# Windowed attention on eight cores: the layer norm's deviation moved to ScalarE, the input loads to GpSimd

## The chip, the cores and the metric

The kernel runs on all eight cores of one Trainium2 chip. Each core works on its own eighth of the batch, 1,024 images, and no data passes between cores. A run's time is that of the slowest core, in device microseconds (us). The engines of a core are called as in the profile: PE is TensorE (PEld its weight loads), DVE is VectorE, ACT is ScalarE, POOL is GpSimd, and SP is SyncE, which here only issues DMAs.

## What is computed

The input is 8192 images of 9 x 9 pixels and 64 channels. The steps, cut from the reference:

```python
x = x + layer(_gn(x))              # group norm: 32 groups of 2 channels, over all pixels of an image
# layer:
qkv = einsum('bhwc,oc->bhwo', x, w_qkv)           # 3 x 64 outputs
win = 16 overlapping 3 x 3 windows, stride 2      # 4 heads of 16 channels
attn = softmax(q @ k.T * 0.25 + bias)             # 9 x 9 per window and head
out = attn @ v                                    # added back into a 9 x 9 canvas
h1 = einsum('bhwc,oc->bhwo', canvas, w1) + b1     # 64 -> 32 channels
h1 = (h1 - mean) * rsqrt(var + 1e-05) * ln_g + ln_b    # layer norm over the 32 channels of a pixel
h1 = gelu(h1)
return einsum('bhwc,oc->bhwo', h1, w2) + b2       # 32 -> 64 channels
```

All data is float32.

## The kernel before

A core works in NSTEP = 64 steps of 16 images. On each engine a Python function `iteration(t)` writes out, by hand, what that engine does in iteration t, and every stage of a step has a lag: images loaded and normalised in iteration t, projected one iteration later (LAG_PROJ), scored and put through softmax at lag 2, their weights turned and applied to V at lag 3 (and 4), written to a scratch in HBM and read back as a canvas at lag 5, the hidden layer with its norm at lag 6 (LAG_HID) and the output at lag 8 (LAG_OUT). So one iteration holds parts of nine steps. The images are split into two halves, j = 0 and j = 1, and most stages come twice an iteration. Nothing reorders the work at run time: each engine takes its instructions in the order written, and semaphores tie them together. Iterations in which a GELU runs are called even here (t even, from 8 on), the others odd.

On PE an iteration is four rounds, r = 0 to 3. Round 0 turns weights (L761), scores half 0 (L744), transposes the input (L702), projects V (L726) and computes the hidden layer (`hidden`, L798); round 1 turns weights, projects Q and K of half 0 (L712), computes the output (L823, two matmuls), the variance (L805); round 2 is again weights, scores, input and V, now of half 1; round 3 has the Q and K of half 1, one output matmul, and `spread_rstd` (L812). Each round ends with `attend` (L775).

The stages that the text speaks of:

- **The layer norm.** The mean is taken out by centred weights. ACT copies the hidden values out of PSUM with the bias added (`copy_hid`, L473: `hid`, 128 rows = 4 image groups x 32 channels, 324 columns). POOL squares them (`square_hid`, L365). PE multiplies the squares, as weights, with a matrix of 128 x 4 that averages 32 rows, which leaves the variance with pixels on 108 partitions and 12 columns (`variance`, L805). DVE adds 1e-5 (`pixel_var`, L638), POOL raises to the power -0.5 (`pixel_rstd`, L369) and copies each value 32 times (`widen_rstd`, L376), PE transposes this back to 128 rows of 324 columns in PSUM (`spread_rstd`, L812), and DVE multiplies `hid` by it (`scale_hid`, L645), at the end of its iteration and ahead of `sum_canvas` (L628), for which the next iteration's `hidden` on PE waits. ACT applies GELU (`gelu`, L487).
- **Softmax.** DVE moves the scores out of PSUM with the bias (`shift`: L599), takes the maximum (L602) and subtracts it (L609, two instructions with two inputs in SBUF each); ACT takes the exponential (L449); DVE sums and inverts (`invert`: L616, L619); POOL multiplies (`weigh`, L355, four instructions for each half). 
- **The residual.** POOL adds b2 to the input (`add_b2`, L387, one instruction of 768 columns); DVE adds the output matmuls (`add_y`, L653).
- **ACT's copies.** `copy_v` (L433) ends what `project_qk` (L712) waits for, `copy_k` (L443) what the next `project_v` waits for, since K and V share a bank of PSUM. `copy_q` is L422, `copy_w` L456, `copy_av` L463.
- **Table sets.** ACT holds the functions of one table set at a time. GELU and the exponential are in different sets, so GELU runs for two steps at once in every second iteration, with a load (ACT_TABLE_LOAD) ahead of it and one ahead of the next exponential. Copies need no particular set.
- **Input loads.** ACT issues three DMAs of 108 KB for step t + 2 in each iteration (`load_x`, L480), between the last `copy_w` and the exponential of half 1. The load's rows are 256 bytes long, 432 of them in a DMA. A ring of four buffers (XRING) holds the input.
- `keep_awake` (L830) gives PE matmuls whose result nobody reads, in the first and the last iterations only.

## Time and profile before

| | before |
|---|---|
| time, median of 3 runs | 1159.04 us (1155.49 to 1159.21) |
| the profiled execution's own time | 1154.39 us |
| its span, first to last instruction of the slowest core | 1152.1 us |
| spans of the eight cores | 1140.5 to 1152.1 us |
| granted TensorE clock, mean of each core | 0.987 to 0.995 of full speed |
| busy share of PE, DVE, ACT, POOL | 91%, 84%, 75%, 77% |
| loads of a table set on ACT | 1.28 us each, 60 in the trace |

The profiled execution lies 4.6 us under the median, and 1.1 us under the fastest of the three runs. Busy shares are means over the whole span; all four engines are busy most of the time, and none is busy throughout. An engine's time that is not busy is either a wait for another engine, or time in which its queue issues DMAs (rows with a q behind the engine's name).

### The profile page before, as it was taken

How to read it: one execution, taken by the hardware profiler on the slowest of the kernel's cores; microseconds unless marked ns; L12 is line 12 of the kernel's file. 1: busy time of each engine (PE TensorE's matmuls, PEld its weight loads, DVE VectorE, ACT ScalarE, POOL GpSimd, SP SyncE). 2: the span in 40 equal slices, each digit the busy share in tenths (PEclk: the TensorE clock that was granted, in tenths of full speed). 3: DMA queues.
4: the chain of work that ended last, by engine and by line, in shares of the span. 5: the costliest groups of instructions: out<-in, count | busy, mean ns of one | idle time of the engine just before them, and what ended most of it. 6: DMA issues, size and time to landing. Idle time of an engine off the chain costs nothing.

```text
span 1152.0 us, 54421 instructions; the slowest of 8 cores (1140.5 to 1152.1 us)
## 1 busy us (share of the span) xinstructions
PE 1042.8 (91%) x21790; PEld 876.6 (76%) x21790; DVE 963.3 (84%) x2891; ACT 866.5 (75%) x1726; POOL 886.2 (77%) x1163
## 2 busy tenths in 40 slices
PE   8988988999999999999898999899999999999977
PEld 7777877777877777777777777777778777777765
DVE  6988888888889888988888888888988988888732
ACT  4877787787788887778777778778778887877730
POOL 4768778778877877887877887887787787788632
PEclk9999999999999999999999999999999999999997
DMA  3577677778778777877777877777877777786662
GB/s 83 133 178 199 177 190 202 192 193 208 204 198 203 196 195 203 204 198 188 210 178 197 209 192 183 212 197 193 211 194 194 206 203 195 194 213 181 183 165 78
DMA packets 278509, 216.96 MB, mean 188 GB/s; under 512 B 107506, under 2 KB 242162, under 8 KB 278260
## 3 DMA queue, kind: packets, MB, share of 16 engines
q1 hardware_dynamic: 193012, 192.25, 63.1%
q10 hardware_dynamic: 85248, 21.24, 8.4%
q8 instruction: 174, 2.85, 1.1%
q14 instruction: 75, 0.61, 0.2%
HBM read 93.07 MB, written 82.58 MB: 152 GB/s over the span
## 4 chain that ended last, share of the span: by engine, by line
PE 41%; DVE 21%; issue 11%; SPq 10%; ACT 8%; DMA 4%; ACTq 3%; POOL 0%; DVEq 0%
PE ps L775 7%; PE ps L761 6%; PE ps L712 6%; PE ps L744 6%; DVE prob L609 5%; PE ps L823 5%; SPq L249 4%; ACTq L480 3%; PE ps L798 3%; DMA turned<-flat 3%; DVE canvas L628 3%; SPq L259 3%; PE ps L726 3%; PE ps L805 2%; DVE top L602 2%
## 5 line engine op out<-in xcount | busy, mean ns | idle before, releaser
L355 POOL TENSOR_TENSOR wgt<-prob,total 128x144 f32<-128x144 f32 x512 | 254.0, 527 | 4.4 <-DVE total L619 4.4
L443 ACT ACTIVATE kmask<-ps 32x360 f32<-32x360 f32 x512 | 236.2, 461 | 15.7 <-PE ps L712 11.2
L775 PE MATMUL ps<-turned,vd 128*32 128x72 f32 x8192 | 198.7, 236 | 38.1 <-DMA turned<-flat 36.0
L775 PEld LDWEIGHTS ps<-turned,vd 128*32 128x32 f32 x8192 | 161.6, 147 | 63.9 <-DMA turned<-flat 44.8
L609 DVE TENSOR_TENSOR prob<-score,top 128x288 f32<-128x288 f32 x256 | 186.0, 766 | 4.4
L712 PE MATMUL ps<-xn,wqk_s 128*128 128x360 f32 x512 | 178.4, 471 | 8.4 <-ACT vnat L433 8.0
L329 POOL TENSOR_TENSOR gn_rstd<-gn_var,minus_half 128x4 f32<-128x4 f32 x128 | 129.6, 1012 | 63.8 <-DVE gn_var L586 55.1
L449 ACT ACTIVATE prob<-prob 128x576 f32<-128x576 f32 x128 | 88.0, 687 | 113.5 <-issue 66.3
L365 POOL TENSOR_TENSOR hid_sq<-hid 128x324 f32<-128x324 f32 x64 | 54.4, 850 | 151.4 <-ACT hid L473 151.4
L761 PE MATMUL ps<-cst,wgt 128*128 128x128 f32 x1024 | 168.4, 287 | 0.5 <-ACT flat L456 0.5
L422 ACT ACTIVATE qbd<-ps,cst 128x480 f32<-128x480 f32 x256 | 159.2, 677 | 3.2
L369 POOL TENSOR_TENSOR ln_rstd<-ln_var,minus_half 108x12 f32<-108x12 f32 x64 | 145.3, 2270 | 11.9 <-DVE ln_var L638 11.8
L726 PE MATMUL ps<-wv_s,xn 128*90 128x128 f32 x1024 | 136.1, 276 | 6.8 <-ACT kmask L443 5.3
L744 PE MATMUL ps<-kmask,qbd 128*30 128x60 f32 x8192 | 141.8, 222 | 0.0
L339 POOL TENSOR_TENSOR xn<-xc,gn_rstd 128x180 f32<-128x180 f32 x256 | 127.0, 517 | 17.3 <-issue 0.4
L744 PEld LDWEIGHTS ps<-kmask,qbd 128*30 128x30 f32 x8192 | 121.3, 109 | 21.8 <-issue 21.6
L599 DVE TENSOR_TENSOR score<-ps,bias_s 128x480 f32<-128x480 f32 x128 | 83.2, 650 | 62.8 <-PE ps L744 62.7
L653 DVE TENSOR_TENSOR xres<-ps,xres 108x512 f32<-108x512 f32 (+1 forms) x128 | 70.5, 551 | 71.9 <-PE ps L823 71.9
L387 POOL TENSOR_TENSOR xres<-xin,b_row 108x768 f32<-108x768 f32 x64 | 129.8, 2027 | 0.0
L726 PEld LDWEIGHTS ps<-wv_s,xn 128*90 128x90 f32 x1024 | 117.1, 160 | 12.7 <-issue 11.9
L463 ACT ACTIVATE att<-ps 128x288 f32<-128x288 f32 x256 | 104.3, 407 | 29.0 <-PE ps L775 22.1
L761 PEld LDWEIGHTS ps<-cst,wgt 128*128 128x128 f32 x1024 | 108.0, 141 | 19.7 <-issue 0.8
(52 smaller groups left out, 1809.9 us busy)
## 6 DMA issues: line engine op xcount, KB each, us to landing
turned<-flat SPq DMA_DIRECT2D x512, 72.0 KB, 3.7
o_scr<-att SPq DMA_DIRECT2D x128, 288.0 KB, 4.7
canvas<-o_scr SPq DMA_DIRECT2D x64, 576.0 KB, 5.4
vd<-v_scr SPq DMA_DIRECT2D x512, 64.0 KB, 2.8
v_scr<-vnat SPq DMA_DIRECT2D x64, 360.0 KB, 3.9
xin<-in_x ACTq DMA_DIRECT2D x192, 108.0 KB
out_y<-xres SPq DMA_DIRECT2D x64, 324.0 KB
cst<-in_consts SPq DMA_DIRECT2D x1, 131.0 KB, 2.8
```

The lines of the kernel that those rows point to most:

```text
L329: nc.gpsimd.tensor_tensor(gn_rstd[:, at], gn_var[:, at], minus_half[:, 0:4], ALU.pow).then_inc(gn_rstd_ready[j], 1)
L355: ins = nc.gpsimd.tensor_tensor(view(wgt[j], 0, P, w * PAIRS * P + hh * KEYS + 2 * w, (BLOCK, 16), (5, 3), (1, 3)), view(prob[j], 0, P, hh ...
L369: nc.gpsimd.tensor_tensor(ln_rstd[0:PART, :], ln_var[0:PART, :], minus_half[0:PART, 0:PARTS * 4], ALU.pow).then_inc(ln_rstd_ready, 1)
L387: nc.gpsimd.tensor_tensor(view(xres[s % RING], 0, XROWS, 0, (C, XPARTS), (XPARTS * C, 4), (1, C)), view(xin[s % XRING], 0, XROWS, 0, (4 * ...
L422: ins = nc.scalar.activation(view(qbd[j], 0, P, h * UNIT, (8 * UNIT, 8), (2 * UNIT, 4), (1, UNIT)), view(ps, 0, P, QB, (GP // 2, 8), (10, ...
L443: ins = nc.scalar.activation(kmask[j][n * 32:n * 32 + 32, n * QCOLS:(n + 1) * QCOLS], ps[n * 32:n * 32 + 32, KB:KB + QCOLS], ACT.Copy)
L609: ins = nc.vector.tensor_tensor(view(prob[j], 0, P, w * NT, (18, 32), (3, 3), (1, 3)), view(score[j], 0, P, 2 * w, (UNIT, 32), (5, 3), (1, ...
L712: ins = nc.tensor.matmul(ps[:, to:to + QCOLS], wqk_s[:, n * P:(n + 1) * P], xn[s % 2][:, j * QCOLS:(j + 1) * QCOLS], start=True, stop=True)
L726: ins = nc.tensor.matmul(view(ps, 0, GP, VK + kk * 4 * C + rr * 4, (VREST // 2, 2 * HD), (1, 4)), xn[s % 2][:, at:at + GP], wv_s[:, :], st ...
L744: ins = nc.tensor.matmul(view(ps, 32 * a, 2 * UNIT, to, (8 * UNIT, 2), (1, 2 * UNIT)), qbd[j][:, at:at + 2 * UNIT], view(kmask[j], 0, P, k ...
L761: ins = nc.tensor.transpose(ps[:, to:to + P], wgt[r // 2][:, at:at + P], order[w])
L775: ins = nc.tensor.matmul(view(ps, 64 * e + 32 * hp, 32, OB + a * 4 * NT, (16 * NT, 2), (1, 4 * NT)), view(vd[s % VRING], 0, P, at, (VREST, ...
```

## The change

ScalarE computes the deviation: `pixel_rstd` is now on ACT and takes, on all 128 rows and 324 columns, the natural logarithm of the variance in PSUM plus 1e-5 (`ln_eps`), and then exp(-0.5 x) of that in place, in SBUF. It stands behind the exponential of half 0 and ahead of `copy_k` of half 0. The variance matmul has the averaging matrix (now 128 x 128) as its weights and the 324 columns of squares moving, so each pixel's variance already stands on all 32 rows of its group. `pixel_var` on DVE, `pixel_rstd` and `widen_rstd` on POOL and `spread_rstd` on PE are gone, and `scale_hid` reads both inputs from SBUF. The `keep_awake` matmuls that stood ahead of `spread_rstd` stand ahead of `variance`.

The table sets are loaded by hand: GELU's ahead of it, and one that has the logarithm, the exponential and the copies directly behind it. The input loads are issued by POOL, between `add_b2` and the group norm of half 1; the first two come behind POOL's memsets.

```diff
@@ -96,18 +96,17 @@
         hid_sq = sb("hid_sq", HCOLS)
         hid_sc = [sb(f"hid_sc{q}", HCOLS) for q in range(2)]
         act_hid = [sb(f"act_hid{q}", HCOLS) for q in range(2)]
-        ln_var = sb("ln_var", PARTS * 4)
-        ln_rstd = sb("ln_rstd", PARTS * 4)
-        ln_wide = sb("ln_wide", PARTS * P)
+        ln_rstd = sb("ln_rstd", HCOLS)
+        ln_eps = sb("ln_eps", 1)
 
         ident = sb("ident", P)
-        minus_half = sb("minus_half", PARTS * 4)
+        minus_half = sb("minus_half", PAIRS)
         wqk_s = sb("wqk_s", 2 * P)
         wv_s = sb("wv_s", P)
         cst = sb("cst", consts.shape[1])
-        blocks = cst[:, 0:4]
-        order = [cst[:, 4 + w * P:4 + (w + 1) * P] for w in range(2)]
-        head_scale = [cst[:, 4 + 2 * P + h:5 + 2 * P + h] for h in range(2)]
+        blocks = cst[:, 0:P]
+        order = [cst[:, (1 + w) * P:(2 + w) * P] for w in range(2)]
+        head_scale = [cst[:, 3 * P + h:3 * P + h + 1] for h in range(2)]
         bias_s = sb("bias_s", UNIT)
         w1_s = sb("w1_s", HID)
         w1_sum = sb("w1_sum", 1)
@@ -312,6 +308,13 @@
 
         @block.gpsimd
         def _(pool):
+            def load_x(s):
+                slot = s % XRING
+
+                after(pool, biased, s - XRING + 1)
+                for n in range(XPARTS):
+                    nc.gpsimd.dma_start(view(xin[slot], 0, XROWS, n * 4 * C, (C, 4), (1, C)), x_v[s][n]).then_inc(x_in[slot], 16)
+
             nc.gpsimd.memset(ident[:, :], 0.0).then_inc(ident_ready, 1)
             pool.wait_ge(ident_ready, 1)
             nc.gpsimd.affine_select(out=ident[:, :], in_=ident[:, :], compare_op=ALU.not_equal, fill=1.0,
@@ -319,9 +322,12 @@
             nc.gpsimd.memset(minus_half[:, :], -0.5).then_inc(halves_ready, 1)
             nc.gpsimd.memset(w1_bd[:, :], 0.0).then_inc(w1_zero, 1)
             nc.gpsimd.memset(nought[:, :], 0.0).then_inc(halves_ready, 1)
+            nc.gpsimd.memset(ln_eps[:, :], 1e-5).then_inc(halves_ready, 1)
             for j in range(2):
                 nc.gpsimd.memset(kmask[j][:, :], 0.0).then_inc(k_zero, 1)
-            pool.wait_ge(halves_ready, 2)
+            load_x(0)
+            load_x(1)
+            pool.wait_ge(halves_ready, 3)
 
             def group_rstd(s, j):
                 pool.wait_ge(gn_var_ready[j], s + 1)
@@ -364,19 +370,6 @@
                 after(pool, var_done, s)
                 nc.gpsimd.tensor_tensor(hid_sq[:, :], hid[:, :], hid[:, :], ALU.mult).then_inc(hid_squared, 1)
 
-            def pixel_rstd(s):
-                pool.wait_ge(ln_var_ready, s + 1)
-                nc.gpsimd.tensor_tensor(ln_rstd[0:PART, :], ln_var[0:PART, :], minus_half[0:PART, 0:PARTS * 4],
-                                        ALU.pow).then_inc(ln_rstd_ready, 1)
-
-            def widen_rstd(s):
-
-                pool.wait_ge(ln_rstd_ready, s + 1)
-                after(pool, ln_spread, s)
-                nc.gpsimd.tensor_tensor(view(ln_wide, 0, PART, 0, (HID, PARTS * 4), (1, HID)),
-                                        view(ln_rstd, 0, PART, 0, (1, PARTS * 4), (0, HID)),
-                                        view(nought, 0, PART, 0, (0, PARTS * 4), (0, HID)), ALU.add).then_inc(ln_wide_ready, 1)
-
             def add_b2(s):
 
                 if s == 0:
@@ -394,13 +387,12 @@
                 if runs(t):
                     group_rstd(t, 0)
                     normalise(t, 0)
-                if runs(t - LAG_HID):
-                    pixel_rstd(t - LAG_HID)
-                    widen_rstd(t - LAG_HID)
                 if runs(t - LAG_SCORE):
                     weigh(t - LAG_SCORE, 0)
                 if runs(t - LAG_PROJ):
                     add_b2(t - LAG_PROJ)
+                if runs(t + 2):
+                    load_x(t + 2)
                 if runs(t):
                     group_rstd(t, 1)
                     normalise(t, 1)
@@ -472,12 +464,13 @@
                 after(act, hid_squared, s)
                 nc.scalar.activation(hid[:, :], ps[:, HB:HB + HCOLS], ACT.Identity, bias=b1_mid[:, :]).then_inc(hid_copied, 1)
 
-            def load_x(s):
-                slot = s % XRING
-
-                after(act, biased, s - XRING + 1)
-                for n in range(XPARTS):
-                    nc.scalar.dma_start(view(xin[slot], 0, XROWS, n * 4 * C, (C, 4), (1, C)), x_v[s][n]).then_inc(x_in[slot], 16)
+            def pixel_rstd(s):
+                act.wait_ge(var_done, s + 1)
+
+                after(act, ln_scaled, s)
+                nc.scalar.activation(ln_rstd[:, :], ps[:, HB:HB + HCOLS], ACT.Ln, bias=ln_eps[:, :]).then_inc(ln_logged, 1)
+                act.wait_ge(ln_logged, s + 1)
+                nc.scalar.activation(ln_rstd[:, :], ln_rstd[:, :], ACT.Exp, scale=-0.5).then_inc(ln_rstd_ready, 1)
 
             def gelu(s):
                 q = s % 2
@@ -494,11 +487,12 @@
                     copy_w(t - LAG_TURN, 0)
 
                 for s in leaving(t):
-                    if s >= NSTEP - 2:
+                    if s >= NSTEP - 2 or s % 2 == 0:
+                        nc.scalar.preload_act_table_set("gelu_and_others")
                         gelu(s)
-                    elif s % 2 == 0:
-                        gelu(s)
-                        gelu(s + 1)
+                        if s < NSTEP - 2:
+                            gelu(s + 1)
+                        nc.scalar.preload_act_table_set("natural_log_exp_and_others")
                 if runs(t - LAG_PROJ):
                     copy_v(t - LAG_PROJ, 0)
                 if runs(t - LAG_HID):
@@ -509,6 +503,8 @@
                     copy_w(t - LAG_TURN, 1)
                 if runs(t - LAG_SCORE):
                     exponential(t - LAG_SCORE, 0)
+                if runs(t - LAG_HID):
+                    pixel_rstd(t - LAG_HID)
                 if runs(t - LAG_PROJ):
                     copy_k(t - LAG_PROJ, 0)
                     copy_q(t - LAG_PROJ, 0)
@@ -522,8 +518,6 @@
                     copy_av(t - LAG_TURN - 1, 3)
                 if runs(t - LAG_TURN):
                     copy_w(t - LAG_TURN, 3)
-                if runs(t + 2):
-                    load_x(t + 2)
                 if runs(t - LAG_SCORE):
                     exponential(t - LAG_SCORE, 1)
                 if runs(t - LAG_PROJ):
@@ -531,9 +525,8 @@
                     copy_q(t - LAG_PROJ, 1)
 
 
-            load_x(0)
-            load_x(1)
-            act.wait_ge(halves_ready, 2)
+            act.wait_ge(halves_ready, 3)
+            nc.scalar.preload_act_table_set("natural_log_exp_and_others")
             for j in range(2):
                 nc.scalar.activation(turned[j][:, :], view(nought, 0, P, 0, (0, BLOCKS * 2 * TCOLS)), ACT.Copy).then_inc(turned_zero, 1)
             whole(iteration)
@@ -633,16 +626,11 @@
                 dve.wait_ge(columns_summed, s + 1)
                 add(GRID, 2 * KI, (KJ, 2), (WINS, 8), (1, WINS - GRID)).then_inc(canvas_summed, 1)
 
-            def pixel_var(s):
-                dve.wait_ge(var_done, s + 1)
-                nc.vector.tensor_scalar(ln_var[0:PART, :], ps[0:PART, VAR_AT:VAR_AT + PARTS * 4], 1e-5, None,
-                                        ALU.add).then_inc(ln_var_ready, 1)
-
             def scale_hid(s):
-                dve.wait_ge(ln_spread, s + 1)
+                dve.wait_ge(ln_rstd_ready, s + 1)
 
                 after(dve, gelu_done, s - 1)
-                nc.vector.tensor_tensor(hid_sc[s % 2][:, :], hid[:, :], ps[:, HB:HB + HCOLS], ALU.mult).then_inc(ln_scaled, 1)
+                nc.vector.tensor_tensor(hid_sc[s % 2][:, :], hid[:, :], ln_rstd[:, :], ALU.mult).then_inc(ln_scaled, 1)
 
             def add_y(s, u):
 
@@ -665,8 +653,6 @@
                     centre(t, 0)
                 for s in leaving(t)[:1]:
                     add_y(s, 0)
-                if runs(t - LAG_HID):
-                    pixel_var(t - LAG_HID)
                 if runs(t - LAG_SCORE):
                     invert(t - LAG_SCORE, 0)
                     shift(t - LAG_SCORE, 1)
@@ -801,17 +787,7 @@
 
             def variance(s):
                 pe.wait_ge(hid_squared, s + 1)
-                for n in range(PARTS):
-                    ins = nc.tensor.matmul(ps[0:PART, VAR_AT + 4 * n:VAR_AT + 4 * n + 4], hid_sq[:, n * PART:(n + 1) * PART],
-                                           blocks, start=True, stop=True)
-                ins.then_inc(var_done, 1)
-
-            def spread_rstd(s):
-                pe.wait_ge(ln_wide_ready, s + 1)
-                for n in range(PARTS):
-                    ins = nc.tensor.transpose(ps[:, HB + n * PART:HB + (n + 1) * PART], ln_wide[0:PART, n * P:(n + 1) * P],
-                                              ident[0:PART, 0:PART])
-                ins.then_inc(ln_spread, 1)
+                nc.tensor.matmul(ps[:, HB:HB + HCOLS], blocks, hid_sq[:, :], start=True, stop=True).then_inc(var_done, 1)
 
             def output(s, u):
 
@@ -855,13 +831,11 @@
                         for s in leaving(t)[:1]:
                             output(s, j)
                         if r == 1 and runs(t - LAG_HID):
+                            keep_awake(BEFORE_SPREAD, t - NSTEP, XT)
                             variance(t - LAG_HID)
                         for s in leaving(t)[1:] if r == 3 else []:
                             output(s, 0)
                             output(s, 1)
-                        if r == 3 and runs(t - LAG_HID):
-                            keep_awake(BEFORE_SPREAD, t - NSTEP, XT)
-                            spread_rstd(t - LAG_HID)
                     late = t - LAG_TURN - (r < ATTEND)
                     if runs(late):
                         keep_awake(BEFORE_ATTEND, t - NSTEP, XT)
@@ -906,7 +880,7 @@
 
 
     row = np.arange(P)
-    blocks = (row[:, None] // HID == np.arange(4)[None, :]) / HID
+    blocks = (row[:, None] // HID == row[None, :] // HID) / HID
     consts = [blocks]
```

ACT's order in an even iteration before, from the exponential's predecessor in the iteration before it (act_hid is GELU's output, vnat that of `copy_v`, prob the exponential's):

```order
L463 ACTIVATE att<-ps 128x9x2x16
L456 ACTIVATE flat<-ps 128x288
L487 ACT_TABLE_LOAD
L487 ACTIVATE act_hid<-hid_sc,lnb,lng 128x324 x2
L433 ACTIVATE vnat<-ps 90x64x8
L473 ACTIVATE hid<-ps,b_mid 128x324
L463 ACTIVATE att<-ps 128x9x2x16
L456 ACTIVATE flat<-ps 128x288
L449 ACT_TABLE_LOAD
L449 ACTIVATE prob<-prob 128x576
L443 ACTIVATE kmask<-ps 32x360 x4
L422 ACTIVATE qbd<-ps,cst 128x32x15 x2
```

The same place in the changed kernel:

```order
L455 ACTIVATE att<-ps 128x9x2x16
L448 ACTIVATE flat<-ps 128x288
L491 ACT_TABLE_LOAD
L480 ACTIVATE act_hid<-hid_sc,lnb,lng 128x324 x2
L495 ACT_TABLE_LOAD
L425 ACTIVATE vnat<-ps 90x64x8
L465 ACTIVATE hid<-ps,b_mid 128x324
L455 ACTIVATE att<-ps 128x9x2x16
L448 ACTIVATE flat<-ps 128x288
L441 ACTIVATE prob<-prob 128x576
L471 ACTIVATE ln_rstd<-ps,ln_eps 128x324
L473 ACTIVATE ln_rstd<-ln_rstd 128x324
```

The second table load has moved ahead of `copy_v` and `copy_hid`, and two activations stand between the exponential and `copy_k`. On POOL, an iteration before (wgt is `weigh`, xres `add_b2`):

```order
L365 TENSOR_TENSOR hid_sq<-hid 128x324
L329 TENSOR_TENSOR gn_rstd<-gn_var,minus_half 128x4
L339 TENSOR_TENSOR xn<-xc,gn_rstd 128x4x45 x2
L369 TENSOR_TENSOR ln_rstd<-ln_var,minus_half 108x12
L376 TENSOR_TENSOR ln_wide<-ln_rstd,nought 108x384
L355 TENSOR_TENSOR wgt<-prob,total 128x16x3x3 x4
L387 TENSOR_TENSOR xres<-xin,b_row 108x3x4x64
L329 TENSOR_TENSOR gn_rstd<-gn_var,minus_half 128x4
```

And in the changed kernel:

```order
L371 TENSOR_TENSOR hid_sq<-hid 128x324
L335 TENSOR_TENSOR gn_rstd<-gn_var,minus_half 128x4
L345 TENSOR_TENSOR xn<-xc,gn_rstd 128x4x45 x2
L361 TENSOR_TENSOR wgt<-prob,total 128x16x3x3 x4
L380 TENSOR_TENSOR xres<-xin,b_row 108x3x4x64
L316 DMA xin<-in_x 108x4x64 x3
L335 TENSOR_TENSOR gn_rstd<-gn_var,minus_half 128x4
```

The two instructions ahead of `weigh` of half 0 are gone, and three DMAs stand behind `add_b2`.

## Rows read from the trace of the kernel before

**Rows 1.** 20 steps: length; PE, PEld, DVE, ACT, POOL busy us (instructions); clock, DMA share, GB/s.
```profile
390.00:728.00 338.00, 311.40 (x6729) 260.85 (x6729) 298.71 (x898) 267.43 (x536) 275.04 (x358) 1.00 0.77 199
```

**Rows 2.** Timeline of PE: start, us, line, operation, count, idle before and its releaser.
```profile
559.77 1.07 PE L798 MATMUL ps<-canvas,w_bd 128*64 128x128 f32 x20 [1.04 <-DVE canvas L628]
...
562.30 1.45 PE L712 MATMUL ps<-xn,wqk_s 128*128 128x360 f32 x4 [0.18 <-ACT vnat L433]
...
576.67 1.07 PE L798 MATMUL ps<-canvas,w_bd 128*64 128x128 f32 x20 [0.45 <-DVE canvas L628]
...
578.88 1.38 PE L712 MATMUL ps<-xn,wqk_s 128*128 128x360 f32 x4
580.10 1.03 PE L823 MATMUL ps<-w_s,act_hid 128*108 128x256 f32 x4
...
582.83 1.09 PE L744 MATMUL ps<-kmask,qbd 128*30 128x60 f32 x64
...
593.56 1.07 PE L798 MATMUL ps<-canvas,w_bd 128*64 128x128 f32 x20 [0.86 <-DVE canvas L628]
...
596.48 1.45 PE L712 MATMUL ps<-xn,wqk_s 128*128 128x360 f32 x4 [0.56 <-ACT vnat L433]
```

**Rows 3.** Timeline of DVE, same columns.
```profile
582.62 0.55 DVE L619 RECIPROCAL total<-total 128x64 f32<-128x64 f32 x1
...
585.53 2.36 DVE L609 TENSOR_TENSOR prob<-score,top 128x288 f32<-128x288 f32 x2
...
589.22 0.39 DVE L586 TENSOR_SCALAR gn_var<-gn_ag 128x4 f32<-128x4 f32 x1
```

**Rows 4.** Timeline of POOL, same columns.
```profile
582.53 2.26 POOL L369 TENSOR_TENSOR ln_rstd<-ln_var,minus_half 108x12 f32<-108x12 f32 x1
584.87 0.83 POOL L376 TENSOR_TENSOR ln_wide<-ln_rstd,nought 108x384 f32<-108x384 f32 x1
585.65 1.93 POOL L355 TENSOR_TENSOR wgt<-prob,total 128x144 f32<-128x144 f32 x4
587.53 2.05 POOL L387 TENSOR_TENSOR xres<-xin,b_row 108x768 f32<-108x768 f32 x1
...
596.83 0.72 POOL L365 TENSOR_TENSOR hid_sq<-hid 128x324 f32<-128x324 f32 x1 [3.00 <-ACT hid L473]
```

**Rows 5.** One line, L609 on DVE: duration ns min/median/max.
```profile
L609 DVE TENSOR_TENSOR prob<-score,top x256: 441/618/1767, 28.1 to 1092.9; 128x288 f32<-128x288 f32 x128
```

**Rows 6.** Timeline of ACT, same columns as PE's.
```profile
580.30 1.89 ACT L443 ACTIVATE kmask<-ps 32x360 f32<-32x360 f32 x4 [0.23 <-PE ps L712]
582.22 1.24 ACT L422 ACTIVATE qbd<-ps,cst 128x480 f32<-128x480 f32 x2
...
589.00 0.71 ACT L449 ACTIVATE prob<-prob 128x576 f32<-128x576 f32 x1 [2.05 <-issue]
...
593.35 1.28 ACT L487 ACT_TABLE_LOAD   x1
594.64 1.22 ACT L487 ACTIVATE act_hid<-hid_sc,lnb,lng 128x324 f32<-128x324 f32 x2
595.77 0.57 ACT L433 ACTIVATE vnat<-ps 90x512 f32<-90x512 f32 x1
```

**Rows 7.** Groups by line: busy us, mean ns of one, idle before them.
```profile
L473 ACT ACTIVATE hid<-ps,b_mid 128x324 f32<-128x324 f32 x64 | 33.7, 526 | 30.9 <-PE ps L798 30.9
...
L805 PE MATMUL ps<-cst,hid_sq 128*108 128x4 f32 x384 | 41.9, 227 | 0.4 <-POOL hid_sq L365 0.3
...
L812 PE MATMUL ps<-ident,ln_wide 108*128 108x108 f32 x192 | 28.4, 255 | 1.8 <-POOL ln_wide L376 1.8
```

**Rows 8.** One line, L480, the input loads' issues: duration ns min/median/max.
```profile
L480 ACTq DMA_DIRECT2D xin<-in_x x192: 307/711/1537, 0.7 to 1029.2; - x192
```

**Rows 9.** Timeline of the start.
```profile
1.58 2.53 POOL L323 MEMSET kmask<- 128x1440 f32 x2
...
9.95 0.63 DVE L569 BATCH_NORM_STATS2 gn_st<-ps 128x6 f32<-128x81 f32 x4
```

5 lines of the change are left out of this document (1 added, 4 removed).

## The prediction

> **What bounds the kernel now.** I read the busy times of a steady stretch first, then the timelines of PE, DVE, POOL and ACT over two iterations. In 338 us, which are 20 iterations of 16.9 us, PE is busy 311, DVE 299, POOL 275 and ACT 267 [rows 1]: no engine is full, so what ties them together counts. The hidden layer starts at 559.77, 576.67 and 593.56 [rows 2], 16.90 and 16.89 apart, though in the even iterations Q and K start late: 2.53 and 2.92 us behind it (562.30, 596.48), against 2.21 in the odd one (578.88). So that wait, for ACT's copy of V, costs nothing yet. Something else keeps the beat.
>
> I read it from DVE and POOL. The two subtractions of half 1 (L609) take 2.36 us in the odd iteration [rows 3], though one alone can take 0.44 and has taken up to 1.77 [rows 5]: they stretch when POOL works. POOL's pow ends at 584.79, its widening at 585.70, `weigh` of half 0 at 587.58 [rows 4], and the subtractions end at 587.89, 0.31 later. I take it that they get through only as POOL's instructions let them. Then POOL's chain (variance to the power, widening, `weigh`), its release of DVE, and DVE's rest up to `sum_canvas`, 5.67 us (587.89 to 593.56), set the beat.
>
> The Trainium skill's page "SBUF — State Buffer" (section "Who interferes with whom") says that a DVE instruction with two inputs in SBUF contends with a GpSimd instruction that reads SBUF. The trace agrees: the same subtraction takes 0.44 or up to 1.77 us [rows 5]. It also speaks against this change: `scale_hid` now has two such inputs.
>
> **POOL.** The pow and the widening go: 2.26 + 0.83 = 3.1 us. But `weigh` can't move up by that, since it also waits for `invert` of half 0, which ends at 583.17 [rows 3], and 0.08 sooner without `pixel_var`: 583.1. With 1.93 us it ends at 585.05, `add_b2` with 2.05 [rows 4] at 587.1. The subtractions are ready at 585.53, with a variance product of the same length: now behind `add_b2`, an instruction they wait out. Then 587.1 + 2 x 0.44 = 587.95, against 587.89. What is late next is `add_b2`, and nothing is gained in the odd iteration. Behind it `gn_var` (L586) took 0.39 us while `add_b2` ran [rows 3] and should save 0.2; `scale_hid` can lose from 0 to one POOL instruction of about 0.5, I take 0.2. Together nothing: 16.9 us.
>
> **ACT, the odd iteration into the even one.** The exponential of half 1 now starts at 589.00, after 2.05 us in which ACT's queue issues the input loads [rows 6]. Without them it starts when the subtractions end, 587.95: 1.05 us sooner, of which I keep 1.0, because K's copy also waits for PE, which comes later in this round (below). From there ACT works without a pause up to the copy of V, 595.77 + 0.57 = 596.34 [rows 6]. The second table load, 1.28 us, is new in this stretch. So V's copy ends 1.28 - 1.0 = 0.28 later.
>
> The excess over 2.21 us was 0.32 and 0.71, mean 0.51; it becomes about 0.8. Before, POOL's chain hid it. Now `weigh` starts from `invert`, hence from the output product behind Q and K (580.10 + 1.03 = 581.13 [rows 2], 2.04 before `invert` ends), so this wait is part of the beat. An even iteration takes 16.9 + 0.8 us. That is the main term.
>
> The skill's page "ScalarE: Activation LUTs" (section "What ACT_TABLE_LOAD costs") gives 1283 ns for the load and some 1380 ns of drain behind it. By the page the moved load would cost 1.38 us more. The rows show the load, but GELU starts 0.01 us behind its end (593.35 + 1.28, 594.64 [rows 6]), so the measurement decides.
>
> **ACT's two new activations.** A copy of the same 128 x 324 from PSUM takes 526 ns [rows 7]; two make about 1.05 us an iteration. They wait for the variance, so ACT holds K's and Q's copies, two copies for attention and V's second copy behind them. K's copy started at 580.30 [rows 6]; now the variance ends at 581.13 + 0.7 = 581.8 and the two activations at 582.9. With 1.89 for K and 1.24 for Q [rows 6] these end at 584.8 and 586.0, 2.6 us later than before. PE ends the scores at 583.92 [rows 2], transposes the input, and then waits for K in `project_v` some 0.5 us and for the copy behind Q in `attend` as much again, about 1.1 us in all. PE has cover: it stands idle 0.45 to 1.04 us ahead of the next hidden layer [rows 2], and loses `spread_rstd`, 28.4 / 64 = 0.44 us [rows 7]; together 0.9 to 1.5. I cost it at nothing; if the cover is gone, some 0.2 us an iteration, 12 us in all, which is in the range.
>
> **PE's variance.** Six passes of four columns cost 41.9 / 64 = 0.65 us [rows 7]. Instead there are two passes of 324 columns; two of the four of 360 that take 1.38 to 1.45 us make 0.7 at most. Nothing. Its bounds: 0.1 us either way.
>
> **The input loads on POOL.** No row shows a DMA issued by POOL. The nearest below: the quickest issue of these on ACT, 0.31 us, median 0.71 [rows 8]. Above: POOL's longest instruction, 2.26 us [rows 4], as if issuing were software of that size. The room: 275.04 / 20 = 13.75 us busy [rows 1], less 3.1, leaves 6.2 of 16.9, of which small gaps take 0.6, so 5.6 us, or 1.87 for each of three DMAs. I take 1.0, nearer to ACT's row; behind the DMAs only the group norm and `weigh` of half 1 wait, and POOL stands idle up to 3.00 us ahead of the next squares [rows 4]. By the upper end three take 6.8 us, 1.2 too many.
>
> **Start and end.** The first loads come behind POOL's memsets (end at 4.11) instead of at 0.7, with 3 x 1.0 us each; DVE's first statistics start at 9.95 now, behind its own memsets [rows 9]. From 0 to 4 us; I take 2. At the end the last step's norm loses pow, widening and spread (3.5 us) and gains two activations (1.05) and a table load ahead of GELU (1.28), but PE's output matmuls and keep_awake stand in the same stretch. I take 0.5 us saved, from 0 to 3.
>
> **The sum.** GELU runs for two steps in every second iteration from the 8th to the 64th: 28 pairs x 0.8 us = 22.4. With 2 and -0.5: 24 us. The profiled execution's own time is 1154.4 (span 1152.1 and 2.3 around it), so 1178; the median lies 4.6 higher, and by it the sum is 1183. I forecast 1180. Its own range, with w, the wait, from 0.4 to 1.2 us and the bounds above: 1168 to 1196.
>
> **Rivals.**
>
> *The stall goes after all (faster).* `weigh` ends at 585.05 and the subtractions are ready at 585.53. If the order turns, through a `weigh` 0.5 us late or because DVE is let in between, they wait for one instruction of `weigh` (1.93 / 4 = 0.48) and not for `add_b2`: about 1.4 us instead of 2.4, 1.0 less in each iteration. A pair then takes 33.8 + 0.8 - 2.0 = 32.6, 1.2 less than now: 28 pairs give -34, and 1157 + 2 - 34 = 1125. For it: ACT and POOL both have more room than before, DVE needs only 14.9 us an iteration [rows 1]. Against it: both ends hang on the same output product, so the half microsecond between them stays.
>
> *POOL becomes the bound (slower).* It decides from 1.87 us a DMA upwards. At 2.26 us each iteration takes 1.2 us more: 64 x 1.2 = 77, 1157 + 77 = 1234. For it: 432 pieces of 256 bytes in each DMA. Against it: ACT's queue does the same in 0.71.
>
> The page "SBUF — State Buffer" (section "SBUF: two separate sides") adds that DVE's 2-port operations keep GpSimd from writing descriptors. No run here shows it so far; it would only raise this case's chance.
>
> *Nothing changes.* ACT gains the full 2.05 us of the loads, because the subtractions end sooner in the odd iteration: V's copy is 0.8 us earlier and the even wait goes. The beat stays 16.9 us by `add_b2`: 1157 to 1160.
>
> **How the numbers follow.** Forecast 0.48, stall gone 0.28, POOL the bound 0.12, no change 0.12. A measurement of this kernel can tell about 0.3% from no change. Faster: 0.28 and 0.02 of the last, 0.30. Same: 0.10. Slower: 0.60. The range reaches to 1118 for most of the first rival and to 1230 for part of the second; left out are about 0.08 below and 0.08 above.
>
> **What would show it.** Right: hidden layers 16.9 us apart in odd and 17.7 in even iterations; L609 of half 1 still above 2 us, ending right behind `add_b2`; PE waiting about 0.8 us for L433's copy in even iterations; POOL's DMAs under 1.8 us each; ACT's copy of V directly behind a table load. Wrong: L609 at 0.5 us; an even distance without the wait; POOL without idle time ahead of the squares. PE's clock should stay at 1.00 in the stretch [rows 1]; if it falls, all this is beside the point.

## The result and the profile after

The changed kernel takes 1194.88 us, median of 4 runs (1194.68 to 1194.95); the kernel before, beside it on the same chip, 1157.26 (1155.06 to 1159.21). The ratio is 1.0335, 95% interval 1.0315 to 1.0355: slower by 38 us. The forecast was 1180 us, its sum 24 us over the kernel before. One run of "second load later" (1169.70 us) and one of "matmuls in the wait" (1202.25 us, the one that was profiled) lie over 1.5% above the fastest run of the same kernel and are left out of the medians and ratios below.

The page of the changed kernel: span, busy time by engine, one of the DMA queues, the loads' issues, the subtractions (L602, before L609), and POOL's squares (L371).

```profile
span 1193.0 us, 53469 instructions; the slowest of 8 cores (1185.2 to 1193.0 us)
PE 1048.6 (88%) x21342; PEld 840.9 (70%) x21342; DVE 931.1 (78%) x2827; ACT 934.2 (78%) x1861; POOL 838.5 (70%) x1228
...
q0 software_dynamic: 12288, 21.36, 7.5%
...
L371 POOL TENSOR_TENSOR hid_sq<-hid 128x324 f32<-128x324 f32 x64 | 53.4, 835 | 199.5 <-ACT hid L465 199.5
...
L602 DVE TENSOR_TENSOR prob<-score,top 128x288 f32<-128x288 f32 x256 | 166.0, 688 | 4.4
...
L316 POOL DMA_DIRECT2D xin<-in_x x192 | 160.0, 837 | 0.1
```

PE's work is nearly the same, DVE and POOL have less, ACT more. Only ACT's share has grown (78%, before 75%), and it is still idle for a fifth of the span: the time went into waits. Twenty iterations of the changed kernel answer to [rows 1]:

```profile
565.10:915.00 349.90, 313.33 (x6602) 249.77 (x6602) 287.78 (x881) 288.41 (x581) 261.77 (x381) 1.00 0.74 193
```

That is 17.5 us an iteration against 16.9, with PE busy for 15.7 of it (before 15.6) and DVE 14.4 (14.9). PE's waits of before and after, summed over the span (us in total, times, longest), first of the kernel before:

```profile
PE ps L798 <- DVE canvas L628: 51.0, 58, 2.0
PE ps L775 <- DMA turned<-flat: 24.7, 28, 5.3
PE ps L712 <- ACT vnat L433: 9.2, 24, 1.5
PE ps L726 <- ACT kmask L443: 3.6, 9, 1.0
```

and of the changed one (L784 is the hidden layer, L698 Q and K, L761 attend, L712 V):

```profile
PE ps L761 <- DMA turned<-flat: 37.7, 23, 6.0
PE ps L761 <- ACT att L455: 28.7, 60, 0.8
PE ps L698 <- ACT vnat L425: 28.5, 25, 1.8
PE ps L712 <- ACT kmask L435: 14.9, 55, 1.0
PE ps L784 <- DVE canvas L621: 8.3, 16, 4.4
```

DVE's wait (51.0) has nearly gone; three waits for ACT have come in its place, 72.1 us against 14.4 with the 1.6 for `att` that stood in the kernel before. An odd iteration of the changed kernel and the start of the even one behind it, in PE's timeline, answer to [rows 2]:

```profile
599.77 1.07 PE L784 MATMUL ps<-canvas,w_bd 128*64 128x128 f32 x20
...
602.10 1.38 PE L698 MATMUL ps<-xn,wqk_s 128*128 128x360 f32 x4
...
604.18 0.71 PE L790 MATMUL ps<-hid_sq,cst 128*128 128x324 f32 x2
...
607.89 1.08 PE L712 MATMUL ps<-wv_s,xn 128*90 128x128 f32 x8 [0.24 <-ACT kmask L435]
609.44 0.76 PE L761 MATMUL ps<-turned,vd 128*32 128x72 f32 x32 [0.47 <-ACT att L455]
...
616.19 1.07 PE L784 MATMUL ps<-canvas,w_bd 128*64 128x128 f32 x20
...
620.37 1.45 PE L698 MATMUL ps<-xn,wqk_s 128*128 128x360 f32 x4 [1.81 <-ACT vnat L425]
...
634.52 0.76 PE L784 MATMUL ps<-canvas,w_bd 128*64 128x128 f32 x8
```

The odd iteration is 16.42 us long, not 16.9, and ends without a wait for DVE. The even one is 18.33, and holds 1.81 us of waiting for V's copy. ACT in the same stretch, answering to [rows 6]:

```profile
604.92 0.54 ACT L471 ACTIVATE ln_rstd<-ps,ln_eps 128x324 f32<-128x324 f32 x1 [1.64 <-PE ps L790]
605.50 0.47 ACT L473 ACTIVATE ln_rstd<-ln_rstd 128x324 f32<-128x324 f32 x1
...
611.14 0.68 ACT L441 ACTIVATE prob<-prob 128x576 f32<-128x576 f32 x1
612.04 1.90 ACT L435 ACTIVATE kmask<-ps 32x360 f32<-32x360 f32 x4 [0.23 <-PE ps L698]
...
617.11 1.21 ACT L480 ACTIVATE act_hid<-hid_sc,lnb,lng 128x324 f32<-128x324 f32 x2
618.34 1.28 ACT L495 ACT_TABLE_LOAD   x1
619.63 0.59 ACT L425 ACTIVATE vnat<-ps 90x512 f32<-90x512 f32 x1
```

V's copy (619.63) stands directly behind the second load, and hid's copy, hence POOL's squares (620.72), behind V's. DVE and POOL in the odd iteration, answering to [rows 3, 4]:

```profile
608.08 1.84 POOL L380 TENSOR_TENSOR xres<-xin,b_row 108x768 f32<-108x768 f32 x1
608.84 1.77 DVE L602 TENSOR_TENSOR prob<-score,top 128x288 f32<-128x288 f32 x2
```

The subtractions start beside `add_b2` and end 0.69 us behind its end, in 1.77 us. The first of the two lasts 1.40 us, to 0.32 behind that end, and the second 0.45: `add_b2` holds them.

**A table for all that follows.** It is taken from each profiled run, from the 48 iterations on each of the eight cores (384) that begin with the hidden layer of steps 10 to 57. An iteration's length is from one hidden layer to the next. The first two columns are the mean lengths of even and of odd ones, without those that overlap a stretch at half clock; then come the number that do overlap one and their mean, the mean of all, and the median start of Q and K behind the hidden layer in even iterations (2.2 is without a wait). "Half clock" is a record of TensorE's granted clock at 0.5 of full speed, that is 1.2 GHz; in the steady part most such stretches last 3.4 us, some 6.8.

| kernel | even | odd | at half clock: number, mean | all | Q and K, even |
|---|---|---|---|---|---|
| before | 17.01 | 16.91 | 4, 18.51 | 16.97 | 2.54 |
| changed | 17.99 | 16.74 | 33, 20.08 | 17.56 | 3.96 |
| second load later | 16.88 | 16.70 | 8, 20.23 | 16.87 | 2.74 |
| Ln and Exp later | 17.39 | 16.41 | 7, 18.79 | 16.94 | 3.36 |
| both later | 16.55 | 16.51 | 19, 19.09 | 16.66 | 2.21 |
| loads ahead of `add_b2` | 18.20 | 17.08 | 10, 20.06 | 17.71 | 3.55 |
| loads back on ACT | 19.74 | 17.10 | 128, 21.39 | 19.00 | 4.84 |
| before, loads on POOL | 16.71 | 16.60 | 53, 19.54 | 17.06 | 2.63 |
| before, second load early | 18.20 | 16.90 | 57, 20.31 | 17.90 | 4.00 |
| before, short pow | 17.03 | 16.62 | 11, 19.48 | 16.90 | 2.89 |
| matmuls in the wait | 18.07 | 16.70 | 3, 20.25 | 17.41 | 3.94 |
| `add_b2` of 48 columns | 17.33 | 17.15 | 72, 20.12 | 17.79 | 3.01 |
| the same, loads ahead | 17.34 | 17.14 | 51, 20.30 | 17.66 | 2.97 |
| both later, matmuls | 16.63 | 16.63 | 23, 18.74 | 16.76 | 2.21 |

Times of runs are those of the slowest core and the table is a mean over cores, so the two agree only roughly: (17.56 - 16.97) x 62 iterations is 36 us. The spans of the two profiled runs differ by 40.7 us in the mean over the cores (1188.9 against 1148.2). Of this 35.8 lie between the first and the last hidden layer, and 5.0 ahead of the first, which starts at 88.4 us and not at 83.4.

### The profile page after: what moved, and what is told of

Same layout as the page of the kernel before. It is cut to its first block, busy times and chain, and to the rows that moved or that the text cites. A ratio compares the mean times of both kernels' runs of the same rounds, so it can differ in the third digit from the quotient of the medians.

```text
span 1193.0 us, 53469 instructions; the slowest of 8 cores (1185.2 to 1193.0 us)
## 1 busy us (share of the span) xinstructions
PE 1048.6 (88%) x21342; PEld 840.9 (70%) x21342; DVE 931.1 (78%) x2827; ACT 934.2 (78%) x1861; POOL 838.5 (70%) x1228
## 3 DMA queue, kind: packets, MB, share of 16 engines
q0 software_dynamic: 12288, 21.36, 7.5%
## 4 chain that ended last, share of the span: by engine, by line
PE 38%; ACT 20%; issue 14%; DVE 13%; SPq 9%; DMA 4%; POOL 0%; ACTq 0%; DVEq 0%; POOLq 0%
PE ps L698 10%; PE ps L761 6%; ACT qbd L414 5%; PE ps L747 5%; PE ps L799 5%; ACT kmask L435 5%; SPq L245 4%; SPq L255 3%; PE ps L730 3%; PE ps L784 3%; DMA turned<-flat 3%; DVE prob L602 3%; PE ps L790 3%; ACT L491 3%; DVE canvas L621 2%
## 5 line engine op out<-in xcount | busy, mean ns | idle before, releaser
L361 POOL TENSOR_TENSOR wgt<-prob,total 128x144 f32<-128x144 f32 x512 | 241.2, 501 | 76.6 <-DVE total L612 76.6
L761 PE MATMUL ps<-turned,vd 128*32 128x72 f32 x8192 | 202.1, 238 | 67.3 <-DMA turned<-flat 37.7
L761 PEld LDWEIGHTS ps<-turned,vd 128*32 128x32 f32 x8192 | 165.5, 148 | 130.7 <-issue 80.1
L698 PE MATMUL ps<-xn,wqk_s 128*128 128x360 f32 x512 | 181.5, 478 | 28.8 <-ACT vnat L425 28.5
L371 POOL TENSOR_TENSOR hid_sq<-hid 128x324 f32<-128x324 f32 x64 | 53.4, 835 | 199.5 <-ACT hid L465 199.5
L602 DVE TENSOR_TENSOR prob<-score,top 128x288 f32<-128x288 f32 x256 | 166.0, 688 | 4.4
L316 POOL DMA_DIRECT2D xin<-in_x x192 | 160.0, 837 | 0.1
L345 POOL TENSOR_TENSOR xn<-xc,gn_rstd 128x180 f32<-128x180 f32 x256 | 142.1, 576 | 17.0
L712 PE MATMUL ps<-wv_s,xn 128*90 128x128 f32 x1024 | 137.3, 277 | 16.4 <-ACT kmask L435 14.9
L592 DVE TENSOR_TENSOR score<-ps,bias_s 128x480 f32<-128x480 f32 x128 | 83.4, 652 | 87.3 <-PE ps L730 87.1
L712 PEld LDWEIGHTS ps<-wv_s,xn 128*90 128x90 f32 x1024 | 117.0, 160 | 27.0 <-issue 26.6
L698 PEld LDWEIGHTS ps<-xn,wqk_s 128*128 128x128 f32 x512 | 88.0, 192 | 64.2 <-issue 35.7
L448 ACT ACTIVATE flat<-ps 128x288 f32<-128x288 f32 x256 | 106.4, 415 | 18.9 <-PE ps L747 10.6
```

Of the source, the lines that this page charges most:

```text
L316: nc.gpsimd.dma_start(view(xin[slot], 0, XROWS, n * 4 * C, (C, 4), (1, C)), x_v[s][n]).then_inc(x_in[slot], 16)
L345: ins = nc.gpsimd.tensor_tensor(view(xn[s % 2], 0, P, j * QCOLS + g * (GP // 2), (GP, PAIRS), (5, SIDE), (1, 5)), view(xc[j], 0, P, 4 * g, ...
L361: ins = nc.gpsimd.tensor_tensor(view(wgt[j], 0, P, w * PAIRS * P + hh * KEYS + 2 * w, (BLOCK, 16), (5, 3), (1, 3)), view(prob[j], 0, P, hh ...
L602: ins = nc.vector.tensor_tensor(view(prob[j], 0, P, w * NT, (18, 32), (3, 3), (1, 3)), view(score[j], 0, P, 2 * w, (UNIT, 32), (5, 3), (1, ...
L698: ins = nc.tensor.matmul(ps[:, to:to + QCOLS], wqk_s[:, n * P:(n + 1) * P], xn[s % 2][:, j * QCOLS:(j + 1) * QCOLS], start=True, stop=True)
L712: ins = nc.tensor.matmul(view(ps, 0, GP, VK + kk * 4 * C + rr * 4, (VREST // 2, 2 * HD), (1, 4)), xn[s % 2][:, at:at + GP], wv_s[:, :], st ...
```

## The experiments

All ratios are to the kernel before on the same chip, and "less" or "slower" in us compares medians. Diffs are against the changed kernel unless said otherwise.

### The second table load later

```diff
                         if s < NSTEP - 2:
                             gelu(s + 1)
-                        nc.scalar.preload_act_table_set("natural_log_exp_and_others")
...
+                for s in leaving(t):
+                    if s >= NSTEP - 2 or s % 2 == 0:
+                        nc.scalar.preload_act_table_set("natural_log_exp_and_others")
                 if runs(t - LAG_SCORE):
                     exponential(t - LAG_SCORE, 0)
```

> The changed kernel with one edit: the second table load of an even iteration stands directly ahead of the exponential of half 0, as before the change, and not directly behind GELU. Theory 1 (the moved load is in the path that sets the even iterations: ACT's copy of V waits for it, Q and K on PE wait for that copy): V's copy comes 1.28 us earlier in even iterations. PE's wait for it was 1.81 us in one even iteration and 0.42 in the next but one, mean 1.1, so 28 x 1.1 = 31 us less, and the drops of the clock that followed the longer waits go too, some 10 us: 1153 to 1165 us, against 1195 with the load behind GELU. Theory 2 (ACT's order does not matter, PE's many small waits for K and for attention's copies set the beat): the load only changes places with the wait for the variance, 1190 to 1195 us.

Measured: 1156.62 us, ratio 0.9986 (0.9966 to 1.0007), 38 us less than the changed kernel. The load is still there, 1.28 us; only V's copy, hid's copy and two others now go ahead of it. Q and K start at 2.74 instead of 3.96, the even iteration loses 1.1 us, and 8 iterations have a stretch at half clock where 33 had. With this load in its old place the whole loss is gone, as theory 1 has it. PE's waits for ACT in this kernel:

```profile
PE ps L763 <- ACT att L455: 29.6, 62, 0.8
...
PE ps L714 <- ACT kmask L435: 15.9, 59, 1.0
...
PE ps L700 <- ACT vnat L425: 5.8, 16, 0.4
```

Only the wait for V has shrunk (28.5 before the edit). Those for the attention copy and for K stand as they were (28.7 and 14.9), 45.5 us together, and still the kernel takes the time of the kernel before: they fill the idle time that stood ahead of the hidden layer there (51.0, here 8.8). That is the cover that the prediction counts on for the two activations.

### Ln and Exp later

```diff
-                if runs(t - LAG_HID):
-                    pixel_rstd(t - LAG_HID)
                 if runs(t - LAG_PROJ):
                     copy_k(t - LAG_PROJ, 0)
                     copy_q(t - LAG_PROJ, 0)
+                if runs(t - LAG_HID):
+                    pixel_rstd(t - LAG_HID)
```

> The changed kernel with one edit: ACT's logarithm and exponential of the norm stand behind copy_q of half 0 and no longer ahead of copy_k of half 0. ACT waited 1.5 to 1.6 us for the variance there in every iteration. Theory 1 (those waits are covered, only the way to V's copy counts): K's copy comes 2.6 us earlier and PE's waits for it and for attention's copy (0.24 + 0.47 us) go, so ACT reaches the even iteration's V copy about 0.5 us sooner: 28 x 0.5 = 14 us less, 1178 to 1188 us. Theory 2 (the two new activations and their wait are what costs, since ACT is the bound): 64 x 1.5 = 96 us of waiting go, of which at least a third shows: 1160 us or less. Theory 3 (all is set by the second table load): 1192 to 1196 us.

Measured: 1157.95 us, 1.0015 (0.9994 to 1.0036), 37 us less, which lies in theory 2's range. It contradicts the theory that puts all on the table load: the load still stands ahead of V's copy, Q and K still start late (3.36), and yet the even iteration is 17.39, 0.6 less, and the odd one 16.41, 0.3 less. So beside the early load the two activations ahead of K's copy were not covered. PE's two waits that matter here:

```profile
PE ps L784 <- DVE canvas L621: 45.6, 45, 5.5
...
PE ps L698 <- ACT vnat L425: 21.1, 25, 1.1
```

The waits for K and the attention copy have gone (1.0 and 2.5), the one for V is 7 us less, and 37 us of waiting for DVE's canvas have come. The two edits don't add: each alone brings the iteration near the point where something else holds it.

### Both

The two diffs above together.

> The changed kernel with both edits that each took 37 us off it: the second table load directly ahead of the exponential of half 0, and ACT's logarithm and exponential behind copy_q of half 0. Theory 1 (two different delays lie on the same path, ACT's way to the even iteration's V copy; either one taken away lets PE's own work of about 16.3 us be the bound in most iterations): little more is left to win, a pair of iterations goes from 33.7 to 32.8 or so, 28 x 0.9 = 25 us, 1130 us. Theory 2 (the gains add): 1195 - 38 - 37 = 1120 us or less. Theory 3 (something else holds the pair at 33.7): 1150 to 1157 us.

Measured: 1146.35 us, 0.9925 (0.9899 to 0.9951): faster than both kernels, and nearest to theory 3. Even and odd iterations are alike, 16.55 and 16.51, and Q and K never wait for V. What PE waits for now, in its waits of this kernel:

```profile
PE ps L763 <- DMA turned<-flat: 58.0, 40, 4.4
PE ps L786 <- DVE canvas L623: 20.5, 32, 3.7
PE ps L763 <- ACT att L455: 20.5, 34, 0.9
```

Most of it is the DMA that turns the attention weights (24.7 us in the kernel before); the wait for K is 1.0 us and none for V is left.

### The loads ahead of add_b2

```diff
+                if runs(t + 2):
+                    load_x(t + 2)
                 if runs(t - LAG_PROJ):
                     add_b2(t - LAG_PROJ)
-                if runs(t + 2):
-                    load_x(t + 2)
```

> The changed kernel with one edit: on POOL the three input loads are issued ahead of add_b2 and not behind it, so that add_b2, which reads SBUF, no longer stands directly behind weigh of half 0. Theory 1 (the prediction's: DVE's subtractions of half 1 wait out add_b2, and this sets the beat): L602 of half 1 falls from 1.77 to about 0.9 us and each iteration gets 0.9 us shorter, 1195 - 55 = 1140 us. Theory 2 (from the changed kernel's trace, where PE ends project_v at the same moment as DVE ends the canvas, and waits for the canvas 8.3 us in the whole run): L602 falls as much, but PE is then the bound and nothing or little comes of it, 1185 to 1195 us.

Measured: 1207.21 us, 1.0435 (1.0409 to 1.0461), 12 us slower than the changed kernel: neither theory. The subtractions did not become short, and PE waits 37.3 us for DVE's canvas where it was 8.3. POOL and DVE in its timeline:

```profile
610.17 2.50 POOL L316 DMA_DIRECT2D xin<-in_x  x3
610.95 2.04 DVE L602 TENSOR_TENSOR prob<-score,top 128x288 f32<-128x288 f32 x2
612.69 1.97 POOL L380 TENSOR_TENSOR xres<-xin,b_row 108x768 f32<-108x768 f32 x1
```

DVE is held while POOL's row shows only the issuing of DMAs. The first of the two subtractions ends at 612.62, 0.07 us ahead of the start of `add_b2`'s row, the second 0.30 behind it. The odd iteration grew to 17.08 with it. The last experiment but one takes this up.

### The loads back on ACT

On POOL `load_x` goes, its first two steps included; on ACT it stands as in the kernel before:

```diff
                     copy_w(t - LAG_TURN, 3)
+                if runs(t + 2):
+                    load_x(t + 2)
                 if runs(t - LAG_SCORE):
                     exponential(t - LAG_SCORE, 1)
```

> The changed kernel with the input loads back on ACT, at their old place ahead of the exponential of half 1 (and the first two ahead of all). Theory 1 (ACT's way from there to the even iteration's V copy is the bound): ACT gets about 2.4 us of issuing back into that way, less 0.2 us of waits, so an even iteration takes some 2 us more and an odd one between 0 and 1: 28 x 2 to 28 x 3 = 56 to 84, 1250 to 1280 us. Theory 2 (where the loads are issued does not matter, ACT has room): 1190 to 1200 us. Either way POOL is busy 2.5 us less in each iteration, and if POOL mattered the time would fall.

Measured: 1277.21 us, 1.1033 (1.1003 to 1.1063). Theory 1 holds, range included: V's copy comes later still (Q and K at 4.84), the even iteration is 19.74, and 128 of 384 iterations have a stretch at half clock. Taking the loads off ACT is worth 82 us in the changed kernel.

### The kernel before with its loads on POOL

The reverse edit, against the kernel before: `load_x` goes on ACT and stands on POOL, the first two steps behind the memsets.

```diff
                 if runs(t - LAG_PROJ):
                     add_b2(t - LAG_PROJ)
+                if runs(t + 2):
+                    load_x(t + 2)
```

> The kernel before the change with one part of the change: the input loads issued by POOL, behind add_b2. Theory 1 (the prediction's: before the change the beat is set by POOL's chain pow, widening, weigh and the release of DVE's subtractions; ACT's way to the V copy is covered): POOL gets 2.5 us more, behind add_b2, where it has room for about 2.6; ACT's relief buys nothing; 1150 to 1160 us. Theory 2 (ACT's way was already the bound in even iterations): V's copy comes 1 us sooner in the even iterations, and PE's waits for it (0.18 to 0.56 us) go: 1140 to 1150 us. Theory 3 (POOL becomes the bound: 13.75 us busy, 2.5 for the loads, 0.6 of gaps, 16.85 of 16.9): 1165 us or more.

Measured: 1161.79 us, 1.0049 (1.0031 to 1.0067), between the ranges of theories 1 and 3. Alone the same move brings nothing. Outside half clock its iterations are shorter than before's (16.71 and 16.60 against 17.01 and 16.91), but 53 have a stretch at half clock where 4 had, and these are 2.9 us longer in mean: 49 x 2.9 / 384 = 0.37 us an iteration, a little more than the gain of 0.30. The start is longer too: the first hidden layer stands at 88.0 us in the mean over the cores, before at 83.4. POOL still waits 46.5 us for hid (before 149.7), so it is not full.

### The kernel before with its second load early

Against the kernel before, whose loads become explicit for this, the second with the same set as in the changed kernel; nothing else changes.

```diff
+                        nc.scalar.preload_act_table_set("gelu_and_others")
                         gelu(s)
...
+                            gelu(s + 1)
+                            nc.scalar.preload_act_table_set("natural_log_exp_and_others")
```

> The kernel before the change with one part of the change: table sets loaded by hand, the second directly behind GELU (with the set that has logarithm and exponential). Theory 1 (the wait for the V copy in even iterations is covered by POOL's chain before the change): the wait grows from 0.18 to 0.56 us to about 1.5 to 1.8 us, and the time by no more than 10 us, 1157 to 1167. Theory 2 (it counts as much here as in the changed kernel): 1.28 us in each of 28 even iterations, 36 us, and drops of the clock behind the longer waits, 1190 to 1205 us.

Measured: 1217.63 us, 1.0534 (1.0503 to 1.0565), 60 us slower than the kernel before and above the ranges of both theories. POOL's pow, widening and `weigh`, which the prediction says hide the wait for V's copy in the kernel before, hide nothing. An even iteration of it, rows of all engines:

```profile
550.06 1.07 PE L800 MATMUL ps<-canvas,w_bd 128*64 128x128 f32 x20 [1.02 <-DVE canvas L630]
...
552.21 1.28 ACT L502 ACT_TABLE_LOAD   x1
553.50 0.59 ACT L433 ACTIVATE vnat<-ps 90x512 f32<-90x512 f32 x1
553.99 0.52 ACT L473 ACTIVATE hid<-ps,b_mid 128x324 f32<-128x324 f32 x1
...
554.59 0.72 POOL L365 TENSOR_TENSOR hid_sq<-hid 128x324 f32<-128x324 f32 x1 [4.27 <-ACT hid L473]
...
560.57 1.94 POOL L355 TENSOR_TENSOR wgt<-prob,total 128x144 f32<-128x144 f32 x4
560.96 1.86 DVE L611 TENSOR_TENSOR prob<-score,top 128x288 f32<-128x288 f32 x2
...
568.50 1.07 PE L800 MATMUL ps<-canvas,w_bd 128*64 128x128 f32 x20 [0.72 <-DVE canvas L630]
```

The chain is not an independent cover. It begins with the squares, these wait for hid's copy, and that copy stands behind V's in ACT's queue. The squares start 4.53 us behind the hidden layer here and `weigh` ends 12.45 behind it; over the even iterations of all cores outside half clock the medians are 4.30 and 12.24, in the kernel before 2.89 and 10.93. The subtractions end 0.31 us after `weigh` (562.82 against 562.51). The whole chain shifts with V's copy. So PE's wait for the canvas stays (44.1 us, before 51.0), and the one for V comes on top of it (48.2, before 9.2).

### PE kept busy in the wait

```diff
                 after(pe, q_copied[1 - j], s + j)
+                if j == 0 and 8 <= s + LAG_PROJ < NSTEP and (s + LAG_PROJ) & 1 == 0:
+                    keep_awake((3,), 0, QB)
                 pe.wait_ge(v_copied[j], s + 1)
```

> The changed kernel, with three keep_awake matmuls (six passes of 128 columns, about 0.85 us) on PE in each even iteration from the 8th to the 62nd, just ahead of the wait for the V copy. Theory 1 (part of the 38 us are drops of PE's clock behind the 1.8 us waits; in the steady part the eight cores show 7 to 24 us at half speed, against 0 to 3 before the change): these stretches nearly go, and 5 to 10 us with them, less some 0.4 us in the 14 iterations whose wait is only 0.4 us: 1185 to 1192 us. Theory 2 (the clock drops fall in idle time and cost nothing): 1195 to 1202 us.

Measured: 1185.46 us, 1.0264 (1.0226 to 1.0302), 9 us less than the changed kernel (8 by the two ratios) although PE does more. The granted clock tells why: 33 iterations with a stretch at half clock become 3, while the others grow from 17.32 to 17.39 in mean. In the changed kernel 28 of the 34 stretches on the eight cores (between 220 and 1080 us) begin 4 to 5 us into an even iteration. Of one such stretch two windows of PE, ahead of it and in it; the columns are those of [rows 1]:

```profile
685.60:689.00 3.40, 2.19 (x56) 1.86 (x54) 3.21 (x17) 3.36 (x5) 0.50 (x2) 1.00 0.94 248
690.00:693.60 3.60, 3.60 (x9) 2.29 (x8) 0.00 (x0) 1.05 (x3) 2.62 (x4) 0.53 0.46 104
```

PE was idle 1.2 of 3.4 us in the wait for V's copy, then has 3.6 us of work at half speed. Its product of Q and K took 2.25 us there instead of 1.45.

### The power made short, in the kernel before

```diff
-                                        ALU.pow).then_inc(ln_rstd_ready, 1)
+                                        ALU.add).then_inc(ln_rstd_ready, 1)
```

> The kernel before the change, with POOL's power of the layer norm replaced by an addition of the same 12 columns: the deviation is not computed, the output is not the reference's. It takes most of 2.27 us out of POOL's chain and leaves all else. Theory 1 (the prediction's 'what is late next'): weigh of half 0 then waits for invert and ends 6.5 + 1.95 = 8.4 us behind the hidden layer; the subtractions of half 1 wait out add_b2 and end at 11.2 us as before; the beat stays 16.9 us, 1150 to 1157 us. Theory 2 (POOL's chain was the bound and nothing replaces it): up to 1.5 us in each iteration, 1060 to 1110 us. Theory 3 (add_b2 as the next, but PE's and DVE's own work lets an odd iteration fall to the 16.3 us of the changed kernel): 28 x 0.5 to 0.6 us less and the even iterations the same, 1135 to 1148 us.

Measured: 1153.8 us, 0.9962 (0.9932 to 0.9992). The power is replaced by an addition, so the deviation is not computed. The instruction falls from 2.27 to 0.21 us and the kernel gains 4 us, close to the noise (the interval ends at 0.9992). The odd iteration gives 0.3, the even one nothing. The subtractions are let go by `add_b2` now: 60 of them that begin beside it last 1.70 us in mean. That is the prediction's "late next", read rightly.

### A short add_b2

```diff
+                wide = C if s < RING else 4
...
-                nc.gpsimd.tensor_tensor(view(xres[s % RING], 0, XROWS, 0, (C, XPARTS), (XPARTS * C, 4), (1, C)),
+                nc.gpsimd.tensor_tensor(view(xres[s % RING], 0, XROWS, 0, (C, XPARTS), (XPARTS * C, 4), (1, wide)),
```

> The changed kernel with add_b2 cut from 768 to 48 columns from the 11th step on: the residual is added for 4 of 64 channels only, the output is not the reference's. It takes away nearly all of the instruction that DVE's subtractions of half 1 wait out. Theory 1 (add_b2's hold on DVE is part of the beat): L602 of half 1 falls from 1.77 to about 0.9 us; the odd iterations are PE's (no gain), the even ones get up to 0.9 us shorter as far as PE lets them: 28 x 0.3 to 28 x 0.9, 1170 to 1187 us. Theory 2 (PE with its waits for ACT is the bound in both): 1190 to 1197 us.

The residual is added for 4 of 64 channels only. Measured: 1211.42 us, 1.045 (1.0412 to 1.0487), 16 us slower than the changed kernel, outside both theories' ranges. The subtractions did become short: the 108 that start while POOL's row shows the loads take 0.45 us. Outside half clock that is worth only 0.07 us an iteration (17.25 against 17.32), but this is the sum of two changes. The even iteration is 0.66 us shorter (17.33), since the exponential of half 1 and with it V's copy come sooner (Q and K at 3.01, not 3.96), as theory 1 has it. The odd one is 0.41 longer (17.15): PE waits 0.91 us in it for the turned weights, in the mean over the cores and outside half clock, where it waited 0.42. So DVE's release is part of the way to V's copy, and the DMA of the turned weights takes most of it back. Besides, 72 iterations have a stretch at half clock, 39 more, 39 x 2.9 / 384 = 0.29 us an iteration or 18 us over 62. They moved too: 51 of 73 stretches begin 14.6 to 17.8 us into an odd iteration. A window ahead of one and in it:

```profile
614.50:618.00 3.50, 1.51 (x6) 0.83 (x4) 2.51 (x8) 3.21 (x7) 2.21 (x4) 1.00 0.98 252
618.00:621.50 3.50, 2.90 (x68) 2.37 (x72) 1.65 (x4) 1.77 (x5) 1.97 (x4) 0.53 0.81 221
```

PE idles 2 us of 3.5, with ACT's copies made and the DMA of the turned weights on its way (a wait of 2.59 us by the timeline), and is slow behind it. What ran ahead gained next to nothing, and more iterations ran in part at the low clock.

### Loads ahead of the short add_b2

Both edits together, one run: 1213.55 us.

> The changed kernel with the loads ahead of add_b2 and add_b2 cut to 48 columns from the 11th step on (the residual is added for 4 of 64 channels only). With a full add_b2 in this place the subtractions of half 1 took 2.0 us though POOL's row shows DMA issues at that time and add_b2 only behind them. Theory 1 (part of POOL starts add_b2 while the rest issues the DMAs, and it is add_b2's reads that hold DVE off): the pair takes 0.9 us. Theory 2 (issuing the DMAs itself holds DVE off): it still takes 1.7 us or more.

The time was not the question but who held DVE, and here is the row that answers to the 2.04 us above:

```profile
602.53 2.51 POOL L316 DMA_DIRECT2D xin<-in_x  x3
603.28 0.82 DVE L603 TENSOR_TENSOR prob<-score,top 128x288 f32<-128x288 f32 x2
605.05 0.28 POOL L381 TENSOR_TENSOR xres<-xin,b_row 108x48 f32<-108x48 f32 x1
```

The subtractions pass freely beside the same three DMAs. So issuing does not hold DVE; the 768 columns of `add_b2` queued behind it do, though its row starts later. The rows don't show directly whether `add_b2` begins ahead of its row or holds DVE while it waits. But with the full `add_b2` the first subtraction was let go before that row began. An `add_b2` of 1.97 us that begins where `weigh` ends (610.22) would end at 612.19 and let it go 0.32 later, at 612.5, by the distance of the changed kernel; it ended at 612.62. This estimate speaks for the early begin and does not prove it. The Trainium skill's page "Perfetto Trace Analysis" (section "DMA Instruction — SWDGE (GPSIMD)") says that the row of a DMA issued by GpSimd ends when the last of the cores that write descriptors is done, and has no start of its own. By that, such a row is no proof that POOL did nothing else; the two rows above agree with it.

### Both later, and matmuls in the wait that is left

On top of "both", in `attend`, for the fourth round of odd iterations:

```diff
+                after(pe, av_copied[(r - 1) % 4], s if r == 0 else s + 1)
+                if (r + ATTEND) % 4 == 3 and 4 <= s < NSTEP - 6 and (s + LAG_TURN) & 1 == 1:
+                    keep_awake((2,), 0, OB)
                 pe.wait_ge(w_placed[r // 2], landed(s, BLOCKS, 1))
```

> The kernel with both moves (second table load directly ahead of the exponential, Ln and Exp behind the Q copy) measured 1146.35 us, 0.9925 of the kernel before. In its profile PE waits 58.0 us for the turned probabilities, 26 times over 0.9 us, nearly all ahead of the attend matmuls of the last quarter of odd iterations, and the records of TensorE's granted clock on the eight cores show 27 stretches at half speed of about 3.4 us each between 220 and 1080 us, all beginning 11 to 16 us into an odd iteration, beside those waits (in the changed kernel 28 of 34 stand 4 to 5 us into an even one, behind the wait for the V copy). This kernel adds two 128-column matmuls (0.272 us each in an earlier run) ahead of that wait in odd iterations. Theory A: an iteration with such a stretch is about 2.5 us longer only because PE runs at half speed, and work in the idle time prevents it: half-speed stretches fall to a few, 2.4 an average core (more on the slowest) are saved, 6 to 8 us, less what the added matmuls cost where PE did not wait (some 8 of 28 odd iterations times 0.54 = 4 us): 1141 to 1145 us, ratio 0.988 to 0.991. Theory B: the long iterations are long because the transfer is late, and the low clock is only its companion: the stretches go and the time does not fall, 1147 to 1152 us, ratio 0.993 or above.

Measured: 1153.72 us median, of runs that lie from 1145.77 to 1161.53; ratio 0.9957 (0.9933 to 0.9981). Neither theory is borne out: the time is not that of theory A, and theory B has the stretches go. The stretches at half clock between 220 and 1080 us went from 27 to only 20, some of them now at the end of even iterations, and the other iterations grew by 0.10 us. So it stays open whether these stretches can be had back; "both" without them is the better kernel.

## Why the prediction was right in direction and short in size

1194.88 us lies inside the prediction's own range of 1168 to 1196, close to its end. It got there with help from what was not in the sum: the iterations at half clock and 3 us of the start.

- **What bounds the kernel before.** The distances and the release of DVE by POOL were read rightly, and also that `add_b2` is late next when pow goes (the short pow gains 0.3 us in odd iterations alone). The wait for V costs little there (even iterations 17.01, odd 16.91), but "POOL's chain hid it" failed as a reason: the chain hangs on hid's copy behind V's copy. In the kernel before the early load costs 60 us, so the change did not take a cover away there.
- **V's copy, the main term.** Right in mechanism: V's copy directly behind the load, PE waiting for it in even iterations only (1.14 us in mean, 28.5 / 25, forecast 0.8); moving the load gives back the whole loss. The size failed. In the iterations shown, the exponential of half 1 comes 11.37 us behind the hidden layer (611.14 - 599.77) where it was 12.33 (589.00 - 576.67), so ACT gained 0.96, as said (1.0). But from there to V's copy it is 8.49 us and was 6.77: 1.72 more, not 1.28. Of the 0.44, 0.23 is K's copy waiting for PE, a wait that the prediction names and sets against 0.05 only; 0.1 is that V's copy used to start 0.09 us ahead of GELU's end (595.77 against 594.64 + 1.22), and a load does not. And PE came to the next hidden layer 0.47 us sooner (16.42, before 16.89), so it waited longer: 1.72 - 0.96 + 0.47 = 1.23 is what V's copy lost against the hidden layer (3.44 behind it, before 2.21), where 0.28 was forecast.
- **The odd iteration** was to stay 16.9 and is 16.74 in mean. In 87 of 192 it is 16.3 to 16.4. That the subtractions wait out `add_b2` holds, and the order did not turn as the first rival has it. What was mis-sized is when it lets them go: `add_b2` took 1.84 us, not 2.05, and they end 0.69 behind its end, not 2 x 0.44 = 0.88. So they end 10.84 us behind the hidden layer (608.84 + 1.77 - 599.77), where 11.28 was forecast (587.95 - 576.67) and 11.22 measured before. Their 1.77 us miss the sign "above 2" because they started later. DVE was done in time, and PE with its waits for ACT became the bound there.
- **The pair.** 16.9 + 17.7 was forecast, 16.74 + 17.99 = 34.73 is the mean outside half clock, against 33.92 before: 0.81 a pair, by luck the 0.8 forecast. The measured changes are +0.98 and -0.17 where +0.8 and 0 were forecast, and the two errors cancel. 28 pairs make 23 us.
- **PE's clock** "should stay at 1.00". It did not: 29 more iterations with a stretch at half clock in 384, at 20.08 against 17.32, account for 0.21 us an iteration, 13 us. Not all of it is the clock's: 28 of the 33 are even ones, and even ones without a stretch are 17.99, so those with one are 2.1 us longer and not 2.8. A window of 350 us does not show it: the one above still reads 1.00. Keeping PE busy gave back 8 to 9 us.
- **The two new activations** "at nothing": right alone, failed beside the wait for V. They last 0.54 and 0.47 us as estimated (1.05), and PE's waits for K and for the attention copy, foreseen as 1.1 us, are 0.24 and 0.47 in the iteration shown, 14.9 and 28.7 us over the span. With the second load later they stand and cost nothing; with the load early, moving the two gives back 37 us. The idle time ahead of the hidden layer, 0.9 us an iteration before (51.0 / 58), was spent once, and both the wait for V and these drew on it.
- **PE's variance.** Forecast 0.7 us at most, 0.71 in the row at 604.18, before 0.65. No difference.
- **Loads on POOL.** Forecast 1.0 us each, measured 0.837; POOL does not become the bound (199.5 us of waiting for hid). The Trainium skill's page "SBUF — State Buffer" (section "SBUF: two separate sides") says that DVE's 2-port operations keep GpSimd from writing descriptors. Here no issue was held for long: the 192 take 806 ns in minimum and median and 1016 at most; whether DVE ran such an operation beside one, no row shows.

```profile
L316 POOL DMA_DIRECT2D xin<-in_x x192: 806/806/1016, 4.1 to 1068.1; - x192
```

- **Start and end.** In the mean over the eight cores the first hidden layer starts at 88.4 us, before at 83.4, and from the last one to the end it is 18.4 us in both kernels. So +5.0 and 0 against +2 and -0.5: the start was mis-sized and lies outside its bounds of 0 to 4. It is the loads on POOL: the kernel before with its loads on POOL starts at 88.0, the changed one with its loads back on ACT at 83.9. DVE's first statistics come at 12.3 us instead of 9.95, which is half of it; the other half is open.

The cause of most of the loss is shown twice, by the later load and by the later activations: in the changed kernel it takes both, since with either one moved the time is that of the kernel before. Which share each has can't be told, since their effects don't add. How much of it is the clock behind the waits is known only from the one run with matmuls in the wait.

## What to carry to other kernels

An in-order queue is priced by what stands behind the new instruction: 1.28 us placed ahead of the copies cost 38 us in the changed kernel and 60 in the kernel before, and placed behind them nothing. Before a wait is called covered, follow the cover back to its first instruction, and see that it doesn't begin behind the same wait; and a cover can be spent only once. And where iterations get shorter and the time does not, look at TensorE's granted clock on every core: here the iterations with a dip are some 2 to 3 us longer, and enough of them take back the gain.

## What the hardware showed that was not expected

- Iterations with a stretch at half clock are 1.5 to 3.6 us longer than the others, the wait ahead of the stretch included, and their number does not follow the length of the iterations: it is 53 of 384 in a kernel whose other iterations are shorter than those of the kernel before, which has 4, and 3 instead of 33 with matmuls in the wait.
- Three DMAs of 432 pieces of 256 bytes take POOL 2.50 or 2.51 us to issue in 62 of 64 iterations (2.40 and 2.63 in the others); on ACT's queue one took from 0.31 to 1.54 [rows 8]. Its queue shows 12288 packets for 21.36 MB, where ACT's had 85248 for 21.24.
- DVE is held by a POOL instruction that the rows show as not yet begun (2.04 us beside DMA issues), and not by the issues (0.82).
